# First feed-forward stage: up parts of experts 0 and 1 loaded ahead of their down parts, cols and rows issued after x has landed

**Profile.** How to read it: one execution, slowest core, us unless ns; L and a number is a source line. 1 busy time by engine, 2 the same in 40 slices (tenths; PEclk the granted TensorE clock), 3 DMA queues, 4 the chain that set the end, 5 groups by cost and what they waited for, 6 DMA issues and landing times.

```text
span 204.5 us, 4120 instructions; the slowest of 8 cores (199.5 to 204.5 us)
## 1 busy us (share of the span) xinstructions
PE 192.9 (94%) x1593; PEld 162.6 (79%) x1593; DVE 111.0 (54%) x399; ACT 89.1 (44%) x193; POOL 35.0 (17%) x78
## 2 busy tenths in 40 slices
PE   6797999899999999999899999999989999999993
PEld 4597998778768768788699998889867578779982
DVE  1598876563652652652766556792047942579100
ACT  2443321856576575565423214324347164432420
POOL 5285532020120120220400002041020000204100
PEclk9998888999999999999999888999999999999999
DMA  6999999600000000000000000000000000000001
GB/s 127 273 282 357 326 362 328 218 2 0 3 0 0 2 3 0 0 3 0 0 0 5 0 0 3 0 0 3 0 0 5 0 5 3 0 0 3 0 0 29
DMA packets 3158, 11.98 MB, mean 59 GB/s; under 512 B 449, under 2 KB 961, under 8 KB 2881
## 3 DMA queue, kind: packets, MB, share of 16 engines
q1 hardware_dynamic: 2992, 11.67, 18.0%
q10 hardware_dynamic: 146, 0.04, 0.1%
HBM read 11.58 MB, written 0.13 MB: 57 GB/s over the span
## 4 chain that ended last, share of the span: by engine, by line
PE 81%; DVE 8%; DMA 3%; ACT 3%; issue 2%; SPq 0%; DVEq 0%
PE ps L379 8%; PE ps L333 8%; PE ps L574 7%; PE ps L490 4%; PE ps L586 4%; PE ps L368 4%; PE ps L370 4%; PE ps L369 4%; PE ps L502 3%; DMA w<-w_in 3%; PE ps L655 2%; PE ps L603 2%; PE ps L436 2%; PE ps L423 2%; PE ps L319 2%; PE ps L439 2%
## 5 line engine op out<-in xcount | busy, mean ns | idle before, releaser
L1308 POOL TENSOR_TENSOR rstd<-mv,mhalf 128x1 f32<-128x1 f32 x28 | 15.0, 551 | 125.2 <-DVE mv L968 125.2
L333 PE MATMUL ps<-ident_b 128*128 128x256 bf16 x225 | 31.3, 279 | 0.0
L333 PEld LDWEIGHTS ps<-ident_b 128*128 128x128 bf16 x225 | 21.9, 102 | 5.7 <-issue 2.8
L810 ACT ACTIVATE wide<-ps 128x512 f32<-128x512 f32 x18 | 10.7, 597 | 28.2 <-PE ps L370 27.4
L379 PE MATMUL ps<-w,wide 128*128 128x128 f32 x144 | 21.1, 299 | 1.1 <-DVE wide L1017 1.1
L368 PE MATMUL ps<-z_high,w_high 128*128 128x256 f32 x64 | 20.4, 318 | 0.6 <-DVE w_low L1069 0.6
L379 PEld LDWEIGHTS ps<-w,wide 128*128 128x128 f32 x144 | 19.7, 212 | 1.3 <-DVE wide L1017 1.3
L370 PE MATMUL ps<-z_high,w_low 128*128 128x256 f32 x64 | 18.9, 296 | 0.0
L369 PE MATMUL ps<-z_low,w_high 128*128 128x256 f32 x64 | 18.9, 296 | 0.0
L1017 DVE TENSOR_TENSOR wide<-wide,ps 128x512 f32<-128x512 f32 x18 | 12.3, 685 | 11.3 <-ACT wide L810 9.3
L784 ACT COPY xT<-ps 128x128 f32<-128x128 f32 x26 | 6.8, 266 | 22.4 <-PE ps L319 18.8
(11 more groups left out here) (200 smaller groups left out, 381.8 us busy)
## 6 DMA issues: line engine op xcount, KB each, us to landing
w<-w_in SPq DMA_DIRECT2D x2, 2048.0 KB, 26.4
w<-w_in SPq DMA_DIRECT2D x9, 384.0 KB, 9.1
wb<-wb_in SPq DMA_DIRECT2D x4, 768.0 KB, 15.2
wa<-wa_in SPq DMA_DIRECT2D x1, 256.0 KB, 17.0
rope<-rope_in SPq DMA_DIRECT2D x1, 256.0 KB, 18.5
x<-x_in SPq DMA_DIRECT2D x1, 128.0 KB, 3.8
x_out<-x SPq DMA_DIRECT2D x1, 128.0 KB, 2.6
cols<-cols_in ACTq DMA_DIRECT2D x1, 32.5 KB
```

The source lines that it names most:

```text
L333: pe.matmul(ps[:, bank, 0:SPARE_WIDTH].rearrange("p (n c) -> p n c", c=P), ident_b[:], ident_b[:, None, :].broadcast_to([P, SPARE_WIDTH // ...
L810: act.activation(gate[:, e % 2, :], ps[:, UPG[e % 2], :], ACT.Silu).then_inc(silu_done, 1)
L1308: pool.tensor_tensor(rstd[:, t:t + 1], mv[:, t, 1:2], mhalf[:, t:t + 1], ALU.pow).then_inc(root_ready, 1)
```

**Old kernel.**

- time, median of 3 runs: 204.39 us (204.33 to 204.44)
- the profiled execution's own time: 206.25 us
- its span (slowest core, core 0): 204.5 us
- spans of the eight cores: 199.5 to 204.5 us
- TensorE busy (matmul): 192.9 us, 94%
- VectorE, ScalarE, GpSimd busy: 111.0, 89.1, 35.0 us
- chain that ended last: TensorE 81%, VectorE 8%, DMA 3%, ScalarE 3%
- first issue of x to its landing: 3.8 us

**Reference program.**

```python
x = x + 0.5 * _L0_ffn_ref(_layernorm(x), ...)    # the stage that the change touches
x = x + _L0_attn_ref(_layernorm(x), ...)         # four blocks
x = x + 0.5 * _L0_ffn_ref(_layernorm(x), ...)    # the same weights again
x = x + 0.5 * _L1_ffn_ref(_layernorm(x), ...)
x = x + _L1_attn_ref(_layernorm(x), ...)
x = x + 0.5 * _L1_ffn_ref(_layernorm(x), ...)

def _L0_ffn_ref(x, ...):                         # D 128, H 256, 8 experts, top 2
    shared_out = (silu(xf @ sw1) * (xf @ sw3)) @ sw2
    logits = xf @ router_w.T + experts_bias
    rw, sel = top_k(logits, 2);  rw = softmax(rw);  cw = (one_hot(sel, E) * rw[..., None]).sum(1)
    g = einsum('td,edh->teh', xf, w1);  u = einsum('td,edh->teh', xf, w3)
    moe_out = einsum('te,teh,ehd->td', cw, silu(g) * u, w2)
    return moe_out + shared_out
```

**Modification.** The issue of x stays first. Experts 0 and 1 are then loaded as four transfers: up part of 0, up part of 1, down part of 0, down part of 1; `down(0)` and `down(1)` wait for semaphores of their own. ScalarE issues `cols` once x has landed and `rows` after its copy of `z_high`; `cols` and `rows` have a semaphore each.

```diff
+        down_loaded = [sem(f"down_loaded{e}") for e in range(2)]
             sp.dma_start(x[:], a["x"].rearrange("(h p) d -> p h d", p=P)).then_inc(x_loaded, 16)
-            for e in range(EXPERTS0):
+            for part, loaded in ((slice(0, 2 * H0), w0_loaded), (slice(2 * H0, W0), down_loaded)):
+                for e in range(2):
+                    sp.dma_start(w0[:, e, part], a["w0"][e][:, part]).then_inc(loaded[e], 16)
+            for e in range(2, EXPERTS0):
                 sp.dma_start(w0[:, e, :], a["w0"][e]).then_inc(w0_loaded[e], 16)
...
                 def down(e):
+                    if call == 0 and e < 2:
+                        pe.wait_ge(down_loaded[e], 16)
                     pe.wait_ge(prod_done, E + e + 1)
...
                 up(0)
                 if call == 0:
-                    pe.wait_ge(par_loaded, 32)
+                    pe.wait_ge(cols_loaded, 16)
...
                 act.preload_act_table_set(SILU)
+                if call == 0:
+                    act.wait_ge(x_loaded, 16)
+                    act.dma_start(cols[:], a["cols"]).then_inc(cols_loaded, 16)
                 turned_columns(n)
                 for t in HALVES:
                     act.wait_ge(z_ready[t], scaled_at(n) + 1)
                 act.copy(z_high[:], z[:]).then_inc(zh_done, 1)
+                if call == 0:
+                    act.dma_start(rows[:], a["rows"]).then_inc(rows_loaded, 16)
                 if call == 0:
                     high_weights(1)
...
-            act.dma_start(cols[:], a["cols"]).then_inc(par_loaded, 16)
-            act.dma_start(rows[:], a["rows"]).then_inc(par_loaded, 16)
...
-                        dve.wait_ge(par_loaded, 32)
+                        dve.wait_ge(rows_loaded, 16)
```

More of the change, by code:

```diff
@@ L243, in scale_bank @@
             return (0, 4) if n % 2 == 0 else (4, 5)
-        x_loaded, par_loaded = sem("x_loaded"), sem("par_loaded")
+        x_loaded, cols_loaded, rows_loaded = sem("x_loaded"), sem("cols_loaded"), sem("rows_loaded")
         w0_loaded = [sem(f"w0_loaded{e}") for e in range(EXPERTS0)]
+        down_loaded = [sem(f"down_loaded{e}") for e in range(2)]
         wb_loaded = [sem(f"wb_loaded{b}") for b in range(NBLK)]
```

**Predicted.** The prediction took the weights' way in, up to expert 1's landing, as the bound where the change acts. From 204.39 us it took 0.5 for w_high and 0.1 for x, giving 203.8 us, range 203.2 to 204.7.

**Outcome.** Slower: a run takes 1.4% more time than it did.

| | before | changed |
|---|---|---|
| time | 204.41 us (4 runs, 204.33 to 204.50) | 207.64 us (4 runs, 205.27 to 210.09) |
| ratio to before | | 1.0141, 95% interval 1.0088 to 1.0194 |
| span of the profiled execution, slowest core | 204.5 us (core 0) | 206.5 us (core 3) |
| spans of its eight cores | 199.5 to 204.5 us | 200.6 to 206.5 us |
| cols, from issue to landing, the eight cores | TensorE is not seen waiting for it | 5.9 to 9.7 us |

What follows compares the result with a forecast made beforehand.

Steps and rivals of the forecast that it cites:

- cols in time for the logits: TensorE before the router's logits: cols, issued at about 4.7 us, would land at 8.5, before TensorE wants it at 8.85.
- strongest way to a slower time: cols lands at 10.7 us, TensorE stands, up(1) starts after 11.2 and the kernel takes 205.4 us; slower given 0.14.
- The early weights: First stage: expert 1's up part lands sooner, so w_high starts at 8.22 us, 0.5 earlier; up(1) gains at most 0.56.
- x landed 0.43 us earlier in the mean, put at 0.1: Kernel start: x no longer shares the engines with cols and rows, estimated to save 0.1 us.
- the issue of rows, charged at 0.56 us ahead of w_high: ScalarE after z_high: issuing rows takes 0.56 us, so w_high starts at 7.66 + 0.56 = 8.22 us.
- The landing of expert 1's up part: Weights' loads: 256 KB fewer ahead of it save 0.97 us, so it could land at 7.76 instead of 8.73.
- Nothing later has slack to swallow it: After up(1): product(1) and the router's weights move along; TensorE, busy 94% of the span, keeps the 0.5 us gain.
- the forecast of 0.6 us: Whole kernel: the predicted gain, 0.5 us from the earlier w_high and 0.1 us from x, off 204.39 us.

**Why the prediction was wrong.**

The forecast was 203.8 us; the kernel took 207.64 us. The main cause is that cols, issued by ScalarE only once x had landed, arrived 5.9 to 9.7 us later, while TensorE wanted it for the router's logits at about 8 us. TensorE stood 0.44 to 4.82 us on the eight cores. With cols alone put back to ScalarE's first instruction the kernel took 0.9932 of the time before (0.9869 to 0.9996); with the late issues alone and the weights whole it took 1.0187 (1.0046 to 1.0328).

- **The step that failed: cols in time for the logits.** The prediction counted on cols landing by 8.85 us, when TensorE wants it. It took 3.8 us, the way of x at the start, as a guide, and so put the landing at 8.5 us; it kept the late landing as its strongest way to a slower time, 205.4 us with a way of 6 us. That was the case that came, and 6 us was near its low end. The way of x was measured at the start of the kernel, as the first transfer of its queue. With the weights beside it cols took 6 to 10 us, with experts 2 to 8 issued only after it had landed 3.7 to 4.8 us, and as ScalarE's first instruction 2.2 to 3.2 us.
- **The early weights: right in direction, too small.** The prediction had w_high start 0.5 us earlier. It started at 6.77 us instead of 8.16, means of the eight cores. Two terms were off: x landed 0.43 us earlier in the mean, put at 0.1; and the issue of rows, charged at 0.56 us ahead of w_high, ran beside the copy z_high on core 0 (5.98 to 6.47 us, the copy 5.96 to 6.37) and w_high then waited for the weights, not for it. On cores 1, 4 and 6, where the weights had landed by then, the issue kept w_high back by 0.10 to 0.14 us. The landing of expert 1's up part came out near its term: 1.49 us earlier in the mean, against 0.97 us for the bytes and the 0.43 us of x. With the experts' parts loaded as in the change, but cols and rows issued first as before, the kernel took 0.9944 of before (0.9895 to 0.9993).
- **"Nothing later has slack to swallow it" held only in part.** With cols out of the way, up(1) began 0.8 us earlier in the mean (8.82 against 9.66 us) and up(2) 0.4 us (11.74 against 12.13), since the next wait stood close: ScalarE's copy for expert 2 began at 9.54 us against 9.57. In both the same bytes lie ahead of expert 2, which landed at 9.5 us in the mean. A core of the run with cols first has exactly this in its chain: expert 2's landing to 9.43 us, w_high, GpSimd's w_low to 11.43, up(2) at 11.48 us. And where expert 2 came later still, as with cols put into SyncE's queue (10.33 us) or with experts 2 to 8 issued only once cols had landed (11.40 us), the ratio was 0.9979 (0.9910 to 1.0049) and 1.0104 (1.0045 to 1.0164), though up(1) began at about 8.4 us in the mean of both. What was left with cols first, 0.9932 of before, is still no smaller a gain than the forecast of 0.6 us (0.997).
- **A later wait took part of the loss, too.** In the kernel before, TensorE also idled 0.43 to 1.75 us between 15.6 and 17.8 us on six of the eight cores, until VectorE, coming from the router's weights, had expert 2's product for down(2). Core 0 of the kernel before (start, length, TensorE's instruction, idle before it and its releaser):

```profile
17.74 1.36 PE L379 MATMUL ps<-w,wide 128*128 128x128 f32 x8 [1.11 <-DVE wide L1017]
```

In the changed kernel the five cores that had waited 2.03 us or more for cols have no such wait. So on core 0 up(3) began 2.0 us later than before (16.83 against 14.81), but up(4) only 0.3 us (19.16 against 18.83): 1.1 us of the difference is this wait, and in the same stretch the grant was 0.81 before and 1.00 in the changed kernel.

- **The clock, not in the prediction, raised the price.** On the core that waited longest, TensorE idled from 8.7 to 13.5 us, and at 14.5 to 16.5 us its granted clock was 0.50, the 1.2 GHz level. The matmuls of up(1) followed each other at 0.21 us instead of 0.12, which over its 12 is 1.1 us on top of the wait of 4.82 us, an estimate from these rows. Of the eight cores, the five that waited longest fell to 0.50 for a stretch; the other three kept 1.00 to 20 us. The Trainium skill, "TensorE: Matmul & The Clock Gate", Part 1: The HAM clock gate, says that the chip sets this clock by how busy the array has been, 1.2 GHz after idling and 2.4 GHz when active; the trace agrees, 1.00 falling to 0.50 behind the stall and returning after some 3 us of matmuls.

What stays open is the size. The slowest core sets the time, and the landing of cols differs from core to core and from run to run. The same changed kernel, measured a second time elsewhere, took 1.0026 of before (0.9983 to 1.0069), though all its cores waited for cols again, by 0.48 to 3.60 us, and six fell to half the clock. Where the grant was 0.81 also differs from run to run. So the wait and the fall of the clock are shown; that the change costs 1.4% is one measurement, and the second did not find it. Nor was the clock's share tried apart, with TensorE kept busy through the wait.

**What to carry to other kernels.**

A small transfer that a busy engine needs early is issued before the large ones, even if it shares the way with what is needed first: here cols in front cost x about 0.3 us, and cols behind cost TensorE 0.4 to 4.8 us. A landing time read at the start of a kernel, in emptier queues, is not the price of a transfer among 300 GB/s of weights; count it from a row of that stretch. When one load is brought forward, ask which load is needed next: the gain ends where that one lands. A stall is not paid in full either where the engine had a wait of its own further on.

**What the runs showed of the hardware that was not expected.**

The delay of cols has two parts. By the start times of its 128 packets of 260 bytes, on core 0 of the changed kernel the first moved 4.0 us after the issue and the last ended at 9.8 us, 2.4 us after the first; on core 3 they spread over 5.2 us. In the kernel before the first moved 1.1 us after the issue on core 0, and all were through by 3.3 us. The packets themselves took 19 ns in the median of every case, so what is slow is the waiting before and between them, while packets of 2,048 and 3,072 bytes took 84 and 121 ns on the same engines. Both parts shrank when SyncE issued experts 2 to 8 only once cols had landed: the first packet moved 2.5 to 3.1 us after the issue and the 128 spread over 0.8 to 1.5 us, against 3.3 to 4.2 and 1.8 to 4.0 us in the changed kernel measured beside it. With the experts whole, so all in 3,072-byte packets, cols took longer, 8.3 to 10.3 us; whether the size of the packets does that was not tried apart.

The Trainium skill, "DMA: Bandwidth & Descriptors", Queues, rings and completion order, says that every DMA engine serves its queues in turn and changes from one to another only between packets. The runs agree in kind, since the same issue in ScalarE's own queue took 3.7 to 4.8 us once SyncE's queue held less. If 8 rows an engine each let one 121 ns packet by, that alone would be 1.0 us, an estimate from the durations above; the measured spread was 1.9 to 5.2 us on the eight cores of the changed kernel. How the packets of the two queues took turns on one engine is open, since these records do not tell the 16 engines apart.
